# The product of a gated feed-forward written back into PSUM, and split into high and low halves from there

**Profile.** One profiled execution on the slowest core, in us unless ns is written; L12 is line 12 of the kernel. 1 busy time (PEld: TensorE's weight loads), 2 busy tenths in 40 slices (PEclk: granted clock), 3 DMA queues, 4 the chain that ended last, 5 costly groups with the idle time before them and its releaser, 6 DMA issues.

```text
span 1579.0 us, 35037 instructions
## 1 busy us (share of the span) xinstructions
PE 1435.9 (91%) x9623; PEld 1184.8 (75%) x9623; DVE 1216.8 (77%) x2788; ACT 1087.0 (69%) x2281; POOL 850.6 (54%) x749
## 2 busy tenths in 40 slices
PE   6668999999999999999999999999999999999984
PEld 3334555555555599998888988888888988888884
DVE  2651566667567877679999999999999999999984
ACT  3236766767677455567777787777777787777763
POOL 4331014422443430016777777777777777777764
PEclk8765999999999999999999999999999999999997
DMA  1006756776688211425666655656666655556642
GB/s 47 19 5 233 245 185 226 244 255 199 226 287 273 82 42 30 151 66 173 180 181 181 176 171 167 169 167 177 178 181 181 175 172 168 167 167 177 178 127 50
DMA packets 218158, 255.60 MB, mean 162 GB/s; under 512 B 14821, under 2 KB 175751, under 8 KB 217991
## 3 DMA queue, kind: packets, MB, share of 16 engines
q1 hardware_dynamic: 197190, 239.93, 48.0%
q0 software_dynamic: 20928, 15.22, 5.5%
HBM read 183.77 MB, written 72.85 MB: 163 GB/s over the span
## 4 chain that ended last, share of the span: by engine, by line
PE 28%; DMA 24%; DVE 19%; issue 16%; POOL 6%; ACT 4%; DVEq 1%; SPq 1%; POOLq 1%; ACTq 0%
DMA token_sums<-y_rows,row_id 23%; PE bank L872 6%; DVE product L1475 6%; PE bank L860 5%; PE bank L844 4%; DVE same L1442 2%; POOL lo L628 2%; PE bank L853 2%; DVE y_rows L1460 2%; DVE g_lo L1430 2%; PE bank L801 2%; POOL rstd L587 1%; ACT g_hi L1132 1%; PE bank L802 1%; PE bank L923 1%
## 5 line engine op out<-in xcount | busy, mean ns | idle before, releaser
L1430 DVE TENSOR_TENSOR g_lo<-product,g_hi 128x512 fp32r<-128x512 f32 (+1 forms) x444 | 407.1, 917 | 96.5 <-ACT g_hi L1132 94.5
L1132 ACT CAST g_hi<-product 128x512 fp32r<-128x512 f32 (+1 forms) x444 | 259.9, 585 | 245.0 <-DVE product L1475 244.8
L940 PE MATMUL bank<-g_hi,hi 128*128 128x256 f32 (+1 forms) x814 | 240.5, 295 | 57.8 <-DVE g_lo L1430 56.3
L1475 DVE TENSOR_TENSOR product<-act_a,bank 128x512 f32<-128x512 f32 (+1 forms) x444 | 281.5, 634 | 9.3 <-PE bank L924 5.9
L628 POOL TENSOR_TENSOR lo<-raw,hi 128x768 fp32r<-128x768 f32 x189 | 242.0, 1300 | 64.0 <-ACT hi L1073 64.0
L924 PE MATMUL bank<-x_hi,lo_hnT 128*128 128x256 f32 (+1 forms) x946 | 265.4, 281 | 0.0
L1155 ACT ACTIVATE act_a<-bank 128x512 f32<-128x512 f32 (+1 forms) x444 | 246.8, 556 | 3.1 <-PE bank L924 3.1
L941 PE MATMUL bank<-g_lo,hi 128*128 128x256 f32 (+1 forms) x814 | 227.8, 280 | 0.0
L942 PE MATMUL bank<-g_hi,lo 128*128 128x256 f32 (+1 forms) x814 | 227.3, 279 | 0.0
L688 POOL DMA_INDIRECT token_sums<-y_rows,row_id x124 | 193.2, 1558 | 46.6 <-issue 34.3
L940 PEld LDWEIGHTS bank<-g_hi,hi 128*128 128x128 f32 (+1 forms) x814 | 153.0, 188 | 84.6 <-POOL lo_HX L628 31.2
(11 more groups left out here) (230 smaller groups left out, 3656.7 us busy)
## 6 DMA issues: line engine op xcount, KB each, us to landing
raw<-in_ffn_w SPq DMA_DIRECT2D x124, 682.5 KB
pos_scores<-pos_out SPq DMA_DIRECT2D x64, 768.0 KB
raw<-in_ffn_w SPq DMA_DIRECT2D x62, 640.0 KB
pos_in<-pos_scores SPq DMA_DIRECT2D x192, 187.0 KB, 3.2
xe<-dispatched_x SPq DMA_DIRECT2D x62, 144.0 KB
raw<-in_ffn_w SPq DMA_DIRECT2D x62, 42.5 KB
dispatched_x<-pad_rows SPq DMA_DIRECT2D x17, 144.0 KB, 1.9
token_sums<-y_rows,row_id POOLq DMA_INDIRECT x124, 7.1
```

The costliest lines, as they stand in the source:

```text
L940: mm(dst, wh, gh, start=k == 0, stop=False)
L1132: nc.scalar.copy(g_hi[0:rows, c % 2, 0:w], product[0:rows, c % 2, 0:w]).then_inc(g_hi_ready, 1)
L1430: v.tensor_tensor(g_lo[0:rows, c % 2, 0:w], product[0:rows, c % 2, 0:w], g_hi[0:rows, c % 2, 0:w].bitcast(F32), ALU.subtract).then_inc(g_l ...
L1475: v.tensor_tensor(product[0:rows, c % 2, 0:w], act_a[0:rows, c % 2, 0:w], bank[2 + c % 2][0:rows, 0:w], ALU.mult).then_inc(product_ready, 1)
```

**Timings so far.**

- time, median of 3 runs: 1583.82 us (1581.67 to 1584.0)
- profiled execution, span: 1579.0 us
- TensorE busy: 1435.9 us, 91%
- VectorE busy: 1216.8 us, 77%
- ScalarE busy: 1087.0 us, 69%
- GpSimd busy: 850.6 us, 54%

**Reference program.**

```python
def _swiglu(x, w1, w2, w3):
    a = x @ w1
    return a * jax.nn.sigmoid(a) * (x @ w2) @ w3      # 128 -> 1365 -> 128

out = _swiglu(x, sw1, sw2, sw3)
for e in range(E):                                     # E = 16
    out = out + _swiglu(x, w1[e], w2[e], w3[e]) * weights[..., e:e + 1]
```

**Patch.** The tile `product` is gone. VectorE writes the product over `b` in its PSUM bank; ScalarE and VectorE read it there for `g_hi` and `g_lo`. TensorE's `up` for `b` of a chunk now waits for `g_lo`, not for the product, of the chunk two before, which used the same bank. VectorE's own wait ahead of the product is dropped.

```diff
-        product = over("wT", 0, "product", [P, 2, 2 * GT])
...
                     up(s, c, 0, hi1[ws], lo1[ws], a_ps)
                     if w is not None and c == 0:
                         pe.wait_ge(w23_lo_ready, 4 * w + 2)
-                    wait(pe, product_ready, PAIRS * j + c - 1)
+                    wait(pe, g_lo_ready, PAIRS * j + c - 1)
                     up(s, c, 2, hi2[ws], lo2[ws], b_ps)
                     if c >= 2:
                         down(j, s, ws, w, c - 2)
...
-                nc.scalar.copy(g_hi[0:rows, c % 2, 0:w], product[0:rows, c % 2, 0:w]).then_inc(g_hi_ready, 1)
+                nc.scalar.copy(g_hi[0:rows, c % 2, 0:w], bank[2 + c % 2][0:rows, 0:w]).then_inc(g_hi_ready, 1)
...
-                v.tensor_tensor(g_lo[0:rows, c % 2, 0:w], product[0:rows, c % 2, 0:w], g_hi[0:rows, c % 2, 0:w].bitcast(F32),
+                v.tensor_tensor(g_lo[0:rows, c % 2, 0:w], bank[2 + c % 2][0:rows, 0:w], g_hi[0:rows, c % 2, 0:w].bitcast(F32),
                                 ALU.subtract).then_inc(g_lo_ready, 1)
...
                     dve.wait_ge(b_ps, PAIRS * j + c + 1)
-                    wait(dve, g_lo_ready, PAIRS * j + c - 1)
-                    v.tensor_tensor(product[0:rows, c % 2, 0:w], act_a[0:rows, c % 2, 0:w], bank[2 + c % 2][0:rows, 0:w],
+                    v.tensor_tensor(bank[2 + c % 2][0:rows, 0:w], act_a[0:rows, c % 2, 0:w], bank[2 + c % 2][0:rows, 0:w],
                                     ALU.mult).then_inc(product_ready, 1)
```

**Outcome.** Change in run time: +4.2%.

The kernel became slower: 1649.82 us (1648.88 to 1651.78, 4 runs) against 1582.95 us before (1581.67 to 1584.0, 4 runs), a ratio of 1.0425 with a 95% interval of 1.0411 to 1.044. The profiled execution has a span of 1647.2 us.

The account below looks back on a forecast made before the run. VectorE was taken to bound the routed stage, with TensorE capping the gain at about 94 us. Six tenths of that, 56 us, less 3 us in the shared tiles, gave 53 us: 1531 us, range 1492 to 1566.

Parts of the forecast that it names:

- `g_lo` would go from 1035 to about 680 ns: Routed tiles, VectorE: with one operand in PSUM like the product, `g_lo` takes about 680 ns instead of 1035.
- This would free 39 of VectorE's 276 us in 300 us: Routed tiles: 110 `g_lo` at 0.355 us less each free 39 of VectorE's 276 busy us in 300.
- The bank is held until `g_lo` is done: Routed tiles: `up` for `b` waits for `g_lo`, so TensorE has six matmuls, 0.7 us, less slack.
- The new operands would cost nothing elsewhere: `g_hi` from PSUM costs ScalarE nothing, the product stays equal within 50 ns, GpSimd's subtractions should shorten.
- The strongest way to the other side: Longer bank hold costs TensorE 0.25 us in each of 444 chunks, product slower: 1600 us; chance of slower 0.08.
- caps the gain at 35 us of each 300: Routed stage: 2264 matmuls at 0.117 us need 265 us, so at most 35 us per 300, about 94 us.
- six tenths of it would be reached: Routed stage: six tenths of the 94 us ceiling, 56 us, is gained.
- The shared tiles would lose 3 us: Shared tiles, where TensorE is busy 49.86 of 50 us: a loss of 3 us.

**Why the prediction was wrong.**

The forecast was 1531 us, 53 us faster than before; the kernel took 1649.82 us, 67 us slower.

The main cause, outright: VectorE's wait for GpSimd was not removed, it moved from `g_lo` (the low half of a product, which VectorE makes by a subtraction) onto two tiny operations, and from there onto TensorE, which the longer hold of the PSUM bank stops earlier. In each routed tile VectorE computes the routing weights with two operations of 128x4, both of whose tensor sources lie in SBUF. They ran at 553 ns before and at 1442 ns after the change, because they now stand behind GpSimd's subtractions for w3, queued back to back. The `g_lo` behind them came late, and TensorE stood still ahead of the next tile's first matmuls for `b`, which must now wait for this `g_lo`: 41.3 us in 300 us of the routed tiles, 2.0 us in each tile. With the two operations moved to another place of the tile, where they take 234 ns, the changed kernel took 1481.61 us; with GpSimd's subtractions of w3 cut to 8 columns and the operations left where they were, 1483.49 us. So these stalls, with the waits and the lost clock that followed on TensorE, and not the new place of the operands, cost 168 us; with the operations out of GpSimd's way on both sides (1579.57 us with the product in SBUF) the change gains 98 us.

Point by point:

- **`g_lo` would go from 1035 to about 680 ns.** Right: 686 ns beside GpSimd's subtractions, where the kernel before took 692 ns in the shared tiles with GpSimd idle. A subtraction with one operand in PSUM is not held by GpSimd, as the product was not before (678 ns). The Trainium skill says the same (SBUF — State Buffer, "Who interferes with whom"): a VectorE instruction with two SBUF inputs contends with a GpSimd instruction that reads SBUF, one with at most one SBUF input, outside the two-port modes, does not, and the loser waits for the whole instruction. This trace agrees: `g_lo` at 1035 ns with two, 686 ns with one.
- **This would free 39 of VectorE's 276 us in 300 us.** This is the step that failed. It took the wait for GpSimd as a property of `g_lo`, where it belongs to whichever instruction with two SBUF sources comes while GpSimd subtracts. A tile's five full `g_lo` gave back 1.75 us, the two weight operations took 1.78 us, and all of VectorE's operations together add up to only some 0.1 us less a tile. The warning stood in the trace before: 553 ns for an operation four columns wide, with a shortest case of 210 ns. The two controls show the same: in the kernel before, leaving out the two operations (1578.59 us) or moving them (1579.57 us) brought almost nothing, since `g_lo` then took the wait (1091 and 1086 ns).
- **The bank is held until `g_lo` is done, which takes 0.7 us of TensorE's slack.** Right as a mechanism, and small alone: the kernel before with only the longer wait took 1586.23 us, 0.4% more. The forecast spread the slack's loss over all chunks; in the run it is one wait of about 2 us a tile, where a `g_lo` is 2.5 us late. The matmuls with w3 that stand next in TensorE's order need the same `g_lo`, so the hold itself can account for at most some 0.7 us of each wait (an estimate, six matmuls of 117 ns), and for what a shorter wait would have spared of the clock. No run has the late `g_lo` without the hold, so this share stays open.
- **The new operands would cost nothing elsewhere: `g_hi` (ScalarE's rounded copy) no more from PSUM, the product within 50 ns, and GpSimd's subtractions would even shorten.** The first two were right: `g_hi` took 588 ns for 621, the product 696 ns for 678. GpSimd's subtractions of 128x768 went from 1945 to 1846 ns, those of 128x512 from 1289 to 1266 ns, and the longest, of 128x981, stayed as they were (2307 and 2335 ns before, 2310 and 2341 ns after).
- **The strongest way to the other side was a longer hold that costs TensorE 0.25 us in each of 444 chunks, with a slower product in PSUM: 1600 us.** The direction was met, the way was not: TensorE waited once a tile, and the product was hardly slower.
- **Nothing was said of TensorE's clock.** After every third stop of about 2 us the granted clock fell to its lower level for some 3.5 us (0.52 on the mean of that stretch); it was 0.96 on the mean of 300 us of routed tiles, and 1.00 before. A turn with such a fall took 15.85 us, the next one without it 14.28 us. At half speed for 8% of the time this costs about 12 us in 300 us (an estimate from the mean clock). With the wait, 41.3 + 12 = 53 us in 300 us, or 2.65 us for each of the 20.1 tiles in it; over the 62 routed tiles that is 164 us of the 168 that moving the operations gave back.
- **TensorE, at 117 ns a matmul, caps the gain at 35 us of each 300, about 94 us, and six tenths of it would be reached.** The cap was right but for the length of the routed stage, taken as 800 us where 62 tiles of 13.6 us make some 845 us, or 99 us of gain. Six tenths was too little once the stalls were gone: with the weight operations moved TensorE ran all 300 of 300 us at 117 ns a matmul, and the gain over the kernel before was 99.6 us (1581.25 to 1481.61 us).
- **The shared tiles would lose 3 us.** They lost nothing that shows: 426 matmuls in the same 50 us before and after.

**What to carry to other kernels.**

When one instruction is freed of a wait for a resource, look for the next instructions that want the same resource, and ask which of them comes now while it is taken; a tiny operation with a large mean time is the sign. A buffer that is held longer hands the lateness of its last reader to the engine that fills it, so such a change is read together with everything that stands ahead of that reader in its engine's order. Here moving two operations of 0.2 us was worth 168 us with the change, and 2 us without it.

**What the runs showed that was not expected.**

- VectorE's operations with two SBUF sources waited for the end of GpSimd's running subtraction, whatever their own size: a 128x4 operation took from 858 to 1815 ns in the kernel after, and 216 ns on the mean with the subtractions cut short. Casts of 128x1, with one SBUF source, took 0.21 us for two beside the same subtraction.
- TensorE stood still for about 2 us once in a tile, and after every third of these stops (7 of 21 in 300 us) came about 3.5 us at half the clock, although TensorE had been busy for 5.00 of the 5 us before the stop shown. The other stops, as long, cost no clock. The kernel before, whose waits for `g_lo` were at most 1.0 us long, kept a clock of 1.00 in the same stretch.
